# Rounding of expert weights moved to turn units 8, 10, 13 and 14

**Profile.** The page is one execution under the profiler, slowest core; times in us unless marked ns, Lnnn a source line. Parts: engine busy times, 40 slices in busy tenths (PEclk is TensorE's granted clock), DMA queues, the critical chain, the costliest instruction groups (busy, mean ns, idle before and its releaser), DMA issues. The chain is left out here.

```text
span 1408.6 us, 19895 instructions
## 1 busy us (share of the span) xinstructions
PE 1306.7 (93%) x6922; PEld 1086.2 (77%) x6922; DVE 987.0 (70%) x2013; ACT 677.1 (48%) x1353; POOL 752.4 (53%) x631
## 2 busy tenths in 40 slices
PE   8149999999999999999999999999999898968898
PEld 7138888888888888888888888878888786756788
DVE  4867676767677777767676767686768575769852
ACT  4005463636464645454555545454546453435442
POOL 3400414323566667576757685767576888843300
PEclk9669999999999999999999999999999999987899
DMA  6133011322554456354726372637263965020000
GB/s 182 53 95 92 29 40 53 90 83 70 141 135 98 108 132 171 62 134 106 191 42 168 73 195 38 176 64 200 32 174 71 267 99 90 5 71 1 16 16 30
DMA packets 166373, 137.14 MB, mean 97 GB/s; under 512 B 12644, under 2 KB 161412, under 8 KB 166276
## 3 DMA queue, kind: packets, MB, share of 16 engines
q1 hardware_dynamic: 126852, 91.81, 21.3%
q0 software_dynamic: 39424, 44.07, 17.7%
HBM read 74.98 MB, written 60.82 MB: 96 GB/s over the span
## 5 line engine op out<-in xcount | busy, mean ns | idle before, releaser
L908 POOL DMA_INDIRECT acc<-out_sorted,slot x224 | 347.0, 1549 | 66.4 <-issue 64.4
L1354 DVE SCALAR_TENSOR_TENSOR part_v<-pair,gates_v,part_v 128x128 f32<-128x128 f32 x768 | 216.7, 343 | 137.6 <-ACT part_v L1198 137.6
L894 POOL DMA_INDIRECT ctx_sorted<-rows,slot x224 | 218.0, 973 | 151.9 <-DVE rows L1416 86.4
L1380 DVE TENSOR_TENSOR attnT_lo<-turn,attnT_hi 128x512 fp32r<-128x512 f32 x256 | 174.3, 688 | 61.8 <-ACT attnT_hi L1222 61.5
L1198 ACT ACTIVATE part_v<-pair,gates_v 128x128 f32<-128x128 f32 x256 | 81.8, 364 | 275.2 <-PE pair L988 275.2
L1222 ACT ACTIVATE attnT_hi<-turn 128x512 fp32r<-128x512 f32 x256 | 151.6, 599 | 79.3 <-PE turn L1032 76.9
L988 PE MATMUL pair<-wv_lo,yT_hi 128*128 128x512 f32 x512 | 162.3, 398 | 0.0
L988 PE MATMUL pair<-wv_hi,yT_hi 128*128 128x512 f32 x512 | 161.9, 397 | 0.0
L1032 PEld LDWEIGHTS turn<-ident,attn 128*128 128x128 f32 x1024 | 124.4, 140 | 47.7 <-DVE attnT_lo L1380 20.0
L988 PE MATMUL pair<-wv_hi,yT_lo 128*128 128x512 f32 x512 | 161.0, 395 | 0.0
L1032 PE MATMUL turn<-ident,attn 128*128 128x128 f32 x1024 | 152.3, 274 | 7.5 <-DVE attnT_lo L1380 6.6
(11 more groups left out here) (290 smaller groups left out, 2940.5 us busy)
## 6 DMA issues: line engine op xcount, KB each, us to landing
out_sorted<-attn SPq DMA_DIRECT2D x70, 512.0 KB
sorted_ctx<-ctx_sorted SPq DMA_DIRECT2D x70, 256.0 KB
raw<-in_L_ffn_v_w_dram SPq DMA_DIRECT2D x16, 512.0 KB, 5.5
raw<-in_L_ffn_o_w_dram SPq DMA_DIRECT2D x8, 1024.0 KB
ctx_sorted<-zeros SPq DMA_DIRECT2D x2, 2560.0 KB, 13.0
ctx_sorted<-rows,slot POOLq DMA_INDIRECT x224
acc<-out_sorted,slot POOLq DMA_INDIRECT x224, 3.9
acc<-in_x_dram SPq DMA_DIRECT2D x4, 512.0 KB, 5.9
```

Of the source, the lines that this page charges most:

```text
L894: nc.gpsimd.indirect_dma_start(out=ctx_sorted[h % 2], out_offset=bass.IndirectOffsetOnAxis(ap=slot[:, s, h, b * TB + t:b * TB + t + 1], ax ...
L908: nc.gpsimd.indirect_dma_start(out=acc[:, n, :], out_offset=None, in_=out_sorted[h % 2], in_offset=bass.IndirectOffsetOnAxis(ap=slot[:, s, ...
L1354: ins = nc.vector.scalar_tensor_tensor(out=part_v[:, n % RING, j, :], in0=value_banks(t)[:, e * P:(e + 1) * P], scalar=gates_v[:, n, h, e: ...
L1380: nc.vector.tensor_tensor(attnT_lo[:, u % PT, :], bank_of(turn, n), f32(attnT_hi[:, u % PT, :]), ALU.subtract).then_inc(turn_done, 1)
```

**Timings so far.**

| What | Value |
|---|---|
| time, median of 3 runs (lowest, highest) | 1410.59 us (1410.16, 1412.09) |
| profiled execution: time, span | 1410.4 us, 1408.6 us |
| TensorE busy, mean granted clock | 1306.7 us (93%), 0.962 of full speed |
| VectorE busy | 987.0 us (70%) |
| GpSimd busy | 752.4 us (53%) |
| ScalarE busy | 677.1 us (48%) |
| ScalarE rounding `wv_hi`, `wo_hi` | 28 x 622 ns, 32 x 624 ns |
| GpSimd subtracting `wv_lo`, `wo_lo` | 28 x 1300 ns, 32 x 1372 ns |

**Computes.**

```python
q = einsum('bsd,hpd->bhsp', x, q_w);  k = einsum('bsd,hpd->bhsp', x, k_w)
xv = einsum('bsd,hedp->bshep', x, v_w)
v = einsum('bshep,bshe->bhsp', xv, gate_v)
att = softmax(einsum('bhqp,bhkp->bhqk', q, k) * SCALE)
ctx = einsum('bhqk,bhkp->bqhp', att, v)
weighted = ctx[:, :, :, None, :] * gate_o[..., None]
out = einsum('bshep,hepd->bsd', weighted, o_w)
```

**Modification.** The four pieces are rounded behind units 8, 10, 13 and 14 instead of 4, 5, 6 and 7, in the passes of both batches. The rounding of query and key weights goes from behind unit 10 to behind the second mix of batch 1, and in head 0, which has no mixes, to the end of the pass. The last rounding of output weights, in the pass (H - 1, 1), stays where it is.

```diff
         EARLY = {9: 0, 12: 1}
-        ROUND_FROM = 4
+        ROUNDS = {8: 0, 10: 1, 13: 2, 14: 3}
...
                             if u == LAG + 1:
                                 split_values(h, b, 3)
-                            if u - ROUND_FROM in range(PC):
-                                if b == 1 and h < H - 1:
-                                    round_v(h + 1, u - ROUND_FROM)
-                                elif b == 0 and h > 0:
-                                    round_o(h - 1, u - ROUND_FROM)
-                            if u == ROUND_FROM + PC + 2 and b == 1 and h < H - 1:
-                                round_qk(h + 1)
+                            if u in ROUNDS and b == 1 and h < H - 1:
+                                round_v(h + 1, ROUNDS[u])
+                            if u in ROUNDS and b == 0 and h > 0:
+                                round_o(h - 1, ROUNDS[u])
                             if u == TB:
                                 split_values(h, b, 4)
...
                             mixed(k, G)
                             if k + 2 < len(mine):
                                 sort_split(mine[k + 2])
+                            if k == 1 and b == 1:
+                                round_qk(h + 1)
+                        if (h, b) == (0, 1):
+                            round_qk(1)
```

**Outcome.** The edit cost 2.7% of the run time.

The changed kernel takes 1448.49 us (median of 6 runs, 1447.68 to 1449.19) against 1410.88 us of the kernel before in the same runs: a ratio of 1.0269, 95% interval 1.0256 to 1.0282. It is slower by 37.6 us. The profiled span grew from 1408.6 to 1447.5 us.

What follows compares the result with a forecast made beforehand. The prediction took TensorE to bound the attention passes. From 1410.6 us it took off 5 for short waits and added 19 for late groups and 2.5 at head 0's end: 1427 us, range 1412 to 1440.

Steps and rivals of the forecast that it cites:

- What the move gives: Turn units: spreading the rounds removes most of TensorE's 6.6 us in 15 waits for low halves, say 5 us.
- The value load at the end of the chain of round, subtraction and queue: Batch-0 pass: last round follows the turned copy at 683.0 us; 0.5, 0.62 and 1.29 us put the load at about 685.4 us.
- The fourth group lands 2.3 to 3 us late: Batch-0 passes, heads 1 to 7: queued behind the value load, the group lands near 692.2 us; seven passes lose about 19 us.
- A wait of 2.5 us at the end of head 0: Head 0 has no mix: query and key rounding follows the last eviction, so the next projection waits 0.60 + 0.62 + 1.29 = 2.5 us.
- The way to no loss that was named: Sync queue: the group load lands beside the value load within 4 us, giving 1406.5 us; faster had chance 0.12, within 0.2% 0.08.

**Why the prediction had the side right and the size wrong.**

Each pass, one for each head and batch, has 16 turn units, in which TensorE transposes attention tiles and multiplies them with the values, and behind them mixes, which multiply groups of sorted rows with the output weights. Weights are split in two for this: ScalarE rounds a high half in four pieces, GpSimd subtracts for the low half. The change rounds the pieces at later units.

The forecast was 1427 us, 16 us slower; the kernel takes 1448.5 us, 37.6 us slower. The main cause of the slowdown is the one forecast: in the passes of batch 0 the sync queue, which works in order, sends the next weights only after GpSimd's last subtraction of the output weights, the loads of the fourth and fifth sorted groups stand behind them in the same queue, and TensorE waits for those loads. With only these two loads put ahead of that wait the kernel took 1419.4 us, 29 us less. With the late wait kept and only the 1 MB of weights put behind the two loads it took 1420.5 us: a group then landed 2.9 us after its issue, not 6.2. With the output weights alone moved it took 1447.4 us.

The Trainium skill's page "DMA: Bandwidth & Descriptors", section "Two DMAs through the same engine are not ordered", states that within one queue of one DMA engine descriptors start in order. The 2.9 and 6.2 us agree with it.

Point by point:

- *What the move gives, about 5 us from TensorE's short waits in the turn units.* Right: the units are 0.3 us shorter in nearly every pass that rounds, 3.7 us in all, and of the 15 waits, 6.6 us together, none is left; one of 4.0 us in the last pass is new.
- *The value load at the end of the chain of round, subtraction and queue.* Right: the last round began 0.5 us after the turned copy, GpSimd took 1.29 us, and the load was issued 2.1 us after the round began.
- *The fourth group lands 2.3 to 3 us late for its turn on TensorE in seven passes, which lose about 19 us.* This is the step that failed, in its size: these passes lost 34.3 us. The bare waits were close: in heads 1 to 6 TensorE waits 2.6 to 4.5 us a pass, 19.3 us in all, and in the pass with ten groups 9.0 us where it was 4.1. But these passes lengthened by 34.3 us, not by the waits' 24.2. Behind five of the six waits in heads 1 to 6 the granted clock fell from 1.00 to 0.50, for about 3 us and in one pass for nearly 7, and the matmuls of that time took up to twice as long: in the seven passes TensorE was busy 9.7 us longer with the same number of matmuls. In head 3, where the clock stayed at 1.00, a wait of 2.6 us cost 2.9 us, and in head 5 one of 4.5 us cost 6.8 us. The forecast priced the wait and not the slow clock behind it. The other part is the pass with ten groups, where several loads were late and not only one: TensorE waited five times there, three times before.
- *A wait of 2.5 us at the end of head 0, where the query and key weights are rounded last.* The wait was 2.5 us, as forecast, but the cost was 5.5 us, more than twice that, for the same reason: the clock stood at 0.50 from 217 to 221 us, and TensorE was busy 3.0 us longer. With this one rounding put back the kernel took 6.4 us less, 5.0 of them there.
- *Left out: the last pass.* Its units took 4.4 us more. There a VectorE operation with two SBUF operands, otherwise 0.3 us long, met a row of four GpSimd subtractions and lasted until the row was over. Before, it met the same row near its end and took 2.04 us; now GpSimd comes to the row 2.8 us later in the pass, and it took 4.83 us. The forecast did not ask what GpSimd's delay would make of this meeting.
- *The way to no loss that was named: the group lands beside the weights, within 4 us.* It did not happen: the groups took 6.2 us.

The sum by what the traces show, from the seven passes, head 0's end, the last pass and the turn units: 34.3 + 5.5 + 4.4 - 3.7 = 40.5 us, against 38.9 us more span, the rest being small differences elsewhere.

One thing was expected of the experiments and fell. With the output weights early and the value and query/key weights late, a time of about 1414 us was expected, and it was 1446.4 us. The group waits were gone, but GpSimd, pushed back in the batch-1 passes, came to its four subtractions late and ran them in one burst of 5.49 us; a VectorE addition lasted 6.25 us, and the units of the batch-0 passes from head 3 on took 28 to 29 us instead of 21.8. So either half of the change alone costs about 36 us, by different mechanisms, and both together 37.6 us: with the output weights also late, the burst has gaps again. With the subtractions moved ahead of the gathers those units were back at 21.8 us, but the total only at 1440.8 us, since the delayed gathers brought the same meeting into the batch-1 passes and delayed the end.

That the half clock makes up the 10 us between the longer stretches and the bare waits is read from the passes side by side: TensorE's busy time grew by 1.3 to 2.3 us in each of the five passes of heads 1 to 6 in which the clock fell, and by 0.16 us in the one in which it did not. No run held the clock up through a wait. What makes the waits differ from pass to pass, 2.6 to 4.5 us, and why the clock did not fall behind the shortest, stays open.

**What to carry to other kernels.**

When a piece of work is moved later on an idle engine, follow its last result to every queue that waits for it, and list what stands behind that wait in the queue: here two small loads with a deadline stood behind a large one without. Price a stall of a busy TensorE above its bare length, from the granted clock of the stretch behind it. An engine that works in order carries a delay into its next jobs, and jobs that were spaced by waits run as a burst once they are late.

**What the runs showed of the hardware.**

The granted clock fell to one half after a wait of TensorE of 2.80 us, and only one to two microseconds after work had begun again; it was back at 1.00 some 3 us later. After the wait of 2.5 us at the end of head 0 it was at 0.50 as soon as work began, and after one of 2.6 us in head 3 it stayed at 1.00. In the kernel before, whose longest wait of TensorE in that time was 2.1 us, it was 1.00 from 99 to 1197 us.

A VectorE operation that reads two SBUF operands, 0.2 to 0.3 us long otherwise, ended only when a row of GpSimd subtractions was over: it took 6.25 us beside four of them that took 5.49 us, 4.83 us beside four of 5.53 us that had begun 0.86 us earlier, 2.96 us beside two of 3.09 us. Beside a single one of 1.28 us it took 1.28 us. The record of 6.25 us begins 0.6 us ahead of that of its row, and what held the operation at first is not shown. VectorE subtractions with one operand in PSUM kept their 0.69 us: 28 of them lay wholly beside a GpSimd subtraction in the changed kernel. The Trainium skill's page "SBUF — State Buffer", section "SBUF: two separate sides", says that VectorE and GpSimd share one pair of ports as an exclusive lock, for which a VectorE operation with two SBUF inputs competes with a GpSimd operation that reads SBUF. The durations agree, and here the operation got no turn between subtractions that followed each other without a wait.
